# Decoder of two layers on one core: each engine's order of steps from a queue-driven plan in place of one woven list

## Chip, core and metric

One NeuronCore of a Trainium2 chip runs the whole kernel. The metric is the device time of one execution in microseconds (us); the shown time is a median of several executions. All clocks, busy times and waits below come from one profiled execution of the kernel before.

## What is computed

Eight sequences of 256 tokens with 128 channels go through two decoder layers, and every sublayer is added to its input and normalised:

```python
x = _layernorm(x + _L0_attn_ref(x, ...))            # 16 heads of 64, causal softmax attention
x = _layernorm(x + _L0_xattn_ref(x, ctx_512, ...))  # 16 heads of 8: causal self and cross attention, summed
x = _layernorm(x + _L0_ffn_ref(x, ...))             # 64 slots: top-8 routing, a GRU step, slot attention
x = _layernorm(x + _L1_attn_ref(x, ...))            # 16 heads of 64 with rotary positions
x = _layernorm(x + _L1_xattn_ref(x, ctx_512, ...))  # 16 heads of 8, cross attention
x = _layernorm(x + _L1_ffn_ref(x, ...))             # 8 experts, top 2, capacity 512 tokens each
```

## The kernel before

The work is cut into small named steps, and each step issues a few instructions on each engine that takes part in it. An engine runs its own list of steps strictly in order and waits at semaphores; the lists are fixed when the program is built.

- Large attention. `ATT` lists 16 pairs (layer, sequence), each with 8 pairs of heads: 128 units. A unit p is `proj` (queries and keys, L1563), in layer 1 `rope` as well (the halves are swapped by DMAs on SP, L681), `score` (TensorE L1582 to L1593, maxima on VectorE L1159, exponentials on ScalarE L974), `sums` (reciprocals L1165 and the product on GpSimd L848), `v` (L1573), `turn` 0 and 1 (L1602), `vals` (L1613). `score` p waits on TensorE for the exponentials of unit p-1, since the score banks are single. After 8 units `out` (L1627) makes the sublayer's result.
- Small heads. `JOBS` lists 24 jobs (self, cross, last) of 16 heads. A job is `piece` (project L1651, splits "high" and "mid", `store` to DRAM on SP L698), two `stack` loads (L710, L714), 16 `p1` (scores L1673 or L1667, maxima on VectorE L1248), `nm` (maxima turned, split and placed by DMA, L737), 16 `p2` (L1700 or L1694, exponentials on ScalarE L1072), and 4 times `av` (L1714) and `ot` (L1724).
- Chains. `x0`, then 16 `f` steps of the slot network, then a norm and `xT`, one sequence after another; `x1` for layer 1; `m`, the routing for five groups of sequences, whose `send` steps are indirect DMAs of GpSimd.
- The end. Experts (`er` L1836, `eh` L1845, `eo` L1856) for four groups, sent back and fetched again (`back`, L764); sequence 7 goes densely through all 8 experts (`dh` L1870, `do` L1881); `end` sums and normalises.

All other TensorE results go through a ring `G` of six banks, which are taken in TensorE's order. A bank is taken again only when the step that had it six takes ago has been emptied.

The order comes from `weave` (L245): it walks in ticks, six gaps to a unit (`AT`, `unit_steps`), gives out head steps by a credit of 0.52 a gap (0.9 in the first 20 units), and lets each chain go on by one step after a lag of one or two ticks. That gives one list; `steps_of(engine)` (L380) sorts it for each engine after adding offsets by kind of step (`LATE`, L196).

Of the kernel before, what the change touches and what calls it, by code (L numbers as in the profile page):

```python
# [18 lines left out]
NH = 16  # L19
# [135 lines left out]
AT = {"score": 0, "proj": 1, "rope": 1, "v": 3, "turn0": 3, "turn1": 4, "vals": 0, "sums": 5}  # L155
GAPS = 6
SCALAR_TURNS = (1,)
LOOK, ROPE_LOOK = 2, 1
HEADS_PER_GAP = 0.52
FIRST_PER_GAP = 0.9  # L160
FIRST_UNITS = 20
LAST_UNITS = 999
LAST_PER_GAP = 2.0
LAST_LAG = 1
M_LAG = 2
DENSE_LAG = 2
DENSE_START = 16
STORE_LAG = 2
STACK_LAG = 3
MAX_LAG = 6  # L170
STEP_LAG = 2


def unit_steps(i):

    gaps = [[] for _ in range(GAPS)]

    def put(name, p, *step):
        if 0 <= p < NPAIR:
            gaps[AT[name]].append(step)  # L180

    put("score", i, "score", i)
    put("proj", i + LOOK, "proj", i + LOOK)
    if 0 <= i + ROPE_LOOK < NPAIR and ATT[(i + ROPE_LOOK) // NC][0]:
        put("rope", i + ROPE_LOOK, "rope", i + ROPE_LOOK)
    put("v", i - 1, "v", i - 1)
    put("turn0", i - 1, "turn", i - 1, 0)
    put("turn1", i - 1, "turn", i - 1, 1)
    put("vals", i - 2, "vals", i - 2)
    put("sums", i, "sums", i)  # L190
    if 0 <= i + LOOK < NC:
        gaps[0].append(("scale", i + LOOK))
    return gaps


LATE = {"PE": {"out": -0.5, "av": 0.5, "xT": 0.5, "ot": 0.5, "x1": -0.5, "eo": -1}, "DVE": {"score": 0.5, "p1": 0.5, "v": 0.5, "rope": 0.0, "nm": 0.5, "ot": 1.0, "turn0": 0.5, "project": 0.5, "f": 0.5, "sum": 0.0, "sums": 1, "m": 0.5}, "ACT": {"score": 3, "p2": -0.5, "x1": -0.5, "proj": 0.0, "high": -1.0, "turn1": 0, "mid": 0.0, "f": -0.5, "x0": -1, "er": 0.5}, "POOL": {"sums": 1.5, "mid": 1, "norm": 1, "f": 1, "rope": 0.5}, "SP": {"proj": 1, "nm": 1, "stack": 0.5, "context": 0.5}}  # L196
# [5 lines left out]
M_STEPS = ("rl", "top", "struck", "chosen", "seen", "seenb", "pos", "den", "weights", "first", "ranks", "slots") + \  # L202
    tuple(what + str(k) for k in range(TOP) for what in ("where", "what")) + ("into", "copy") + \
    tuple(("send", k, t) for t in range(PT) for k in range(TOP))


def expert_steps():

    steps = [("er", 0)]
    for e in range(NE):  # L210
        steps += [("er", e + 1)] * (e + 1 < NE) + [("eh", e, f) for f in range(FC)]
        steps += [("eo", e - 1, c) for c in range(CC // 2)] * (e > 0)
    return steps + [("eo", NE - 1, c) for c in range(CC // 2)]


def dense_steps(p):

    steps = []
    for e in range(NE):
        steps += [("dh", p, e, h) for h in range(2)] + [("do", p, e - 1)] * (e > 0)  # L220
    return steps + [("do", p, NE - 1), ("end", p, "sum"), ("end", p, "norm")]


ENDS = ((0, "sum"), (1, "sum"), (0, "norm"), (2, "sum"), (1, "norm"), (3, "sum"), (2, "norm"), (3, "norm"))
EXPERT_LAG = 5
EARLY_LAG = 6
# [4 lines left out]
def norm_steps(name):  # L231
    return [("norm", name), ("xT", name)]


def summed(step):

    if step[0] == "out":
        return f"a{step[1]}", step[2]
    if step[0] in ("x0", "x1") and step[2] == "y":
        return step[:2]  # L240
    if step[0] == "f" and step[2] == "yf":
        return "f0", step[1]


def weave():  # L245


    steps, times, done = [], [], {}
    now = 0
    chains = [[[("fill", what) for what in FILLS], lambda: now >= 3, -99],  # L250
              [[("ones rows", s) for s in range(2)], lambda: now >= 1, -99],
              [[("terms", what) for what in ("smean", "c1", "crz")], lambda: now >= GAPS * LOOK + len(FILLS), -99]]

    def put(step):
        steps.append(step)
        done[step] = now

    def since(step, lag):
        return step in done and now >= done[step] + lag

    def chain(items, ready=lambda: True):
        chains.append([list(items), ready, -99])

    for b in range(BATCH):
        chain([("out", 0, b)] + norm_steps(("a0", b)),
              lambda b=b: since(("vals", NC * ATT.index((0, b)) + NC - 1), 1))
        chain([("x0", b, what) for what in ("ysum", "yT", "y")] + norm_steps(("x0", b)) +
              [("f", b, what) for what in F_STEPS] + norm_steps(("f0", b)),
              lambda b=b: since(("ot", NG * JOBS.index(("cross", b)) + NG - 1), STEP_LAG) and
              (b == 0 or ("xT", ("f0", b - 1)) in done))  # L270
        chain([("out", 1, b)] + norm_steps(("a1", b)),
              lambda b=b: since(("vals", NC * ATT.index((1, b)) + NC - 1), 1))
        chain([("x1", b, what) for what in ("yT", "y")] + norm_steps(("x1", b)),
              lambda b=b: since(("ot", NG * JOBS.index(("last", b)) + NG - 1), STEP_LAG))
    for p, items in enumerate(GROUPS):
        wanted = [what for what in M_STEPS if len(what) != 3 or what[0] != "send" or what[2] < NT * len(items)]
        chain([("m", p, what) for what in (wanted if p < ROUTED else WEIGHED)],
              lambda p=p, items=items: all(since(("xT", ("x1", b)), STEP_LAG) for b in items) and
              (p == 0 or ("m", p - 1, "into" if p < ROUTED else "weights") in done))
    chain([("early",)], lambda: since(("out", 0, BATCH - 1), EARLY_LAG))  # L280
    chain([("experts",)], lambda: ("out",) + ATT[-1] in done)
    chain(expert_steps() + [("back",)] + [("end", q, what) for q, what in ENDS], lambda: ("experts",) in done and
          since(("m", ROUTED - 1, ("send", TOP - 1, NT * len(GROUPS[ROUTED - 1]) - 1)), EXPERT_LAG))
    for p in range(ROUTED, len(GROUPS)):
        chain(dense_steps(p), lambda p=p: since(("m", p, "weights"), DENSE_START) and ("experts",) in done and
              (p == ROUTED or ("do", p - 1, NE - 1) in done))
    for n, (k, b) in enumerate(JOBS):
        src = ("a1", b) if k == "last" else ("a0", b)

        def can_load(n=n, src=src):  # L290
            return since(("xT", src), 1) and (n == 0 or ("stack", n - 1, 0) in done) and \
                (n < 2 or ("p2", n - 2, 0) in done)

        chain([("piece", n, what) for what in ("project", "high", "mid", "store")], can_load)
        for hh in range(LOADS):
            chain([("stack", n, hh)], lambda n=n, hh=hh: since(("piece", n, "store"), STORE_LAG) and
                  (n < 2 or ("p2", n - 2, HL * (hh + 1) - 1) in done))
        chain([("nm", n)], lambda n=n: since(("p1", n, NH - 1), 2))
        for q in range(NG):
            chain([("av", NG * n + q), ("ot", NG * n + q)], lambda n=n, q=q: since(("p2", n, HG * q + HG - 1), 2))  # L300

    p1 = [(n, h) for n in range(len(JOBS)) for h in range(NH)]
    p2 = list(p1)
    unit, gap, gaps = -LOOK, 0, unit_steps(-LOOK)
    credit = [0.0, 0.0]
    loaded = 0
    while unit < NPAIR + 3 or p2 or chains:
        first = len(steps)
        if loaded < BATCH and unit >= NC * ATT.index((0, loaded)) - 8:
            put(("load", loaded))  # L310
            loaded += 1
        late = unit >= NPAIR + 3
        if not late:
            mine = gaps[gap]
            blocked = False
            for step in mine:
                if step[0] == "proj" and step[1] % NC == 0:
                    L, b = ATT[step[1] // NC]
                    blocked |= not (since(("xT", ("f0", b)), 1) if L else ("load", b) in done)
                if step[0] == "vals" and step[1] >= NO:  # L320
                    L, b = ATT[(step[1] - NO) // NC]
                    blocked |= ("out", L, b) not in done
            if not blocked:
                for step in mine:
                    put(step)
                gap += 1
                if gap == GAPS:
                    unit, gap = unit + 1, 0
                    gaps = unit_steps(unit)
        due = []  # L330
        for one in [one for one in chains]:
# [4 lines left out]
            if now < last + lag or (last < 0 and not ready()):  # L336
                continue
# [1681 lines left out]
```

How the kernel before makes its waits and increments, by code:

```python
            def swap_halves(g):  # L675
                n = rope_of(g)
                sync.wait_ge(*G.emptied(("qk", g)))
                for there in range(0, P, 32):
                    here = there ^ 32
                    sync.dma_start(swapped[there:there + 32, n % NROPE], raw[here:here + 32, n % NROPE])\
                        .then_inc(*s_swap[n % NROPE].inc(g))
# [1 line left out]
            def load_context(n):  # L684
                o = CTX_JOBS.index(n)
                if o >= 2:
                    sync.wait_ge(*G.filled(("pv", CTX_JOBS[o - 2])))
                sync.dma_start(ctxT[:, o % 2], dram["ctxT"][JOBS[n][1]]).then_inc(*s_ctx[o % 2].inc(n))
# [1 line left out]
            def store_parts(n):  # L691
                sync.wait_ge(*s_po.at((n, "low")))
                if n >= 2:
                    for hh in range(LOADS):
                        sync.wait_ge(*s_stack[n % 2][hh].at(n - 2))
                for w in range(2):
                    sync.dma_start(parts_d[n % 2][w].rearrange("i p n -> p i n"), part[:, :, w])\
                        .then_inc(*s_store[n % 2].inc(n))
# [1 line left out]
            def stack_parts(n, hh):  # L701
                sync.wait_ge(*s_store[n % 2].at(n))
                if n >= 2:
                    sync.wait_ge(*G.filled(("p2", n - 2, HL * (hh + 1) - 1)))
                if n < 2:
                    sync.wait_ge(*s_dv.at(("ones rows", n)))
                q, k = [t[0:STACK, HL * hh:HL * (hh + 1)] for t in stacks[n % 2]]
```

## Time and profile before

| | us |
|---|---|
| median of 3 runs | 1318.17 (1314.44 to 1320.03) |
| the profiled execution | 1312.04 |
| its span, first to last instruction | 1310.3 |
| TensorE busy in it | 1164.5 |
| VectorE / ScalarE / GpSimd busy | 869.2 / 747.8 / 561.8 |

Busy times of engines overlap, so they say which engine is fullest and not what the time is made of. A TensorE instruction takes longer while the granted clock is the lower of its two levels (1.2 GHz in place of 2.4); the clock column of the windows is the mean grant, 1.00 for the upper level and 0.50 for the lower.

### The profile page before, as it was taken

How to read it: one execution, taken by the hardware profiler on the slowest of the kernel's cores; microseconds unless marked ns; L12 is line 12 of the kernel's file. 1: busy time of each engine (PE TensorE's matmuls, PEld its weight loads, DVE VectorE, ACT ScalarE, POOL GpSimd, SP SyncE). 2: the span in 40 equal slices, each digit the busy share in tenths (PEclk: the TensorE clock that was granted, in tenths of full speed). 3: DMA queues.
4: the chain of work that ended last, by engine and by line, in shares of the span. 5: the costliest groups of instructions: out<-in, count | busy, mean ns of one | idle time of the engine just before them, and what ended most of it. 6: DMA issues, size and time to landing. Idle time of an engine off the chain costs nothing.

```text
span 1310.3 us, 28954 instructions
## 1 busy us (share of the span) xinstructions
PE 1164.5 (89%) x10042; PEld 863.8 (66%) x10042; DVE 869.2 (66%) x2504; ACT 747.8 (57%) x2244; POOL 561.8 (43%) x627
## 2 busy tenths in 40 slices
PE   5789999999999999999998999999998997668995
PEld 4567667677776676766776776767665665444784
DVE  4357576768677866867676688689878878372114
ACT  3545665666565666656665556676665665434423
POOL 4332322455234631564223555565555555313441
PEclk9999999999998999999999899999999999865997
DMA  9321211221111311222101333222222221303003
GB/s 244 113 72 38 64 38 32 59 70 48 52 43 52 82 34 38 66 74 59 32 8 39 92 92 85 61 81 63 68 62 58 65 65 41 108 24 85 25 28 89
DMA packets 73502, 83.53 MB, mean 64 GB/s; under 512 B 13475, under 2 KB 54076, under 8 KB 73360
## 3 DMA queue, kind: packets, MB, share of 16 engines
q1 hardware_dynamic: 69088, 73.64, 20.1%
q0 software_dynamic: 2976, 7.70, 2.1%
q8 instruction: 82, 1.34, 0.4%
q14 instruction: 60, 0.49, 0.1%
q10 hardware_dynamic: 1296, 0.36, 0.1%
HBM read 46.11 MB, written 18.67 MB: 49 GB/s over the span
## 4 chain that ended last, share of the span: by engine, by line
PE 59%; DVE 14%; ACT 10%; issue 8%; DMA 4%; POOL 3%; SPq 1%; ACTq 0%; POOLq 0%; DVEq 0%
PE banks L1563 7%; PE banks L1613 7%; ACT hostX L974 6%; PE banks L1714 5%; PE banks L1627 4%; PE banks L1547 4%; PE banks L1593 4%; PE banks L1590 4%; PE banks L1700 3%; PE banks L1602 2%; PE banks L1744 2%; PE banks L1673 2%; DVE nm L1248 2%; PE banks L1845 2%; PE banks L1856 2%
## 5 line engine op out<-in xcount | busy, mean ns | idle before, releaser
L848 POOL TENSOR_TENSOR hostX<-hostX,rsum 128x256 f32<-128x256 f32 (+1 forms) x256 | 207.0, 829 | 295.7 <-DVE rsum L1165 289.2
L1072 ACT ACTIVATE hostP<-banks 128x512 f32<-128x512 f32 (+1 forms) x384 | 215.7, 572 | 99.9 <-PE banks L1700 61.0
L1248 DVE TENSOR_REDUCE nm<-banks 128x2 f32<-128x512 f32 x256 | 173.9, 682 | 54.4 <-PE banks L1673 53.0
L974 ACT ACTIVATE hostX<-banks,nmax 128x128 f32<-128x128 f32 (+1 forms) x512 | 208.2, 431 | 0.0
L1602 PE MATMUL banks<-ident,hostX 128*128 128x128 f32 x768 | 121.3, 276 | 2.2 <-POOL hostX L848 0.9
L1714 PE MATMUL banks<-hostP,va 128*32 128x256 f32 (+1 forms) x1536 | 104.0, 391 | 19.2 <-ACT hostP L1072 17.3
L1613 PE MATMUL banks<-hostX 128*64 128x256 f32 (+1 forms) x1024 | 115.7, 348 | 3.1 <-ACT hostX L983 3.0
L974 ACT ACTIVATION_READ_ACCUMULATOR hostX<-banks,nmax 128x1 f32 x512 | 112.1, 219 | 0.0
L1547 PE MATMUL banks<-mask,identb 128*128 128x128 bf16 x768 | 86.0, 224 | 28.4 <-ACT hostX L974 27.7
L1613 PEld LDWEIGHTS banks<-hostX 128*64 128x64 f32 x1024 | 64.7, 140 | 67.2 <-issue 49.3
L1673 PE MATMUL banks<-hostS 72*128 72x256 bf16 x512 | 99.6, 278 | 9.4 <-DMA hostS<-parts_d 5.8
L840 POOL TENSOR_TENSOR hostX<-hostX 128x512 f32<-128x512 f32 x64 | 81.2, 1269 | 54.4 <-issue 32.9
L1700 PE MATMUL banks<-hostS 75*128 75x256 bf16 x512 | 100.6, 288 | 3.7 <-DVE nm L1248 2.3
L1159 DVE TENSOR_REDUCE nmax<-banks 128x2 f32<-128x256 f32 x128 | 53.8, 421 | 74.3 <-PE banks L1593 73.8
L854 POOL TENSOR_TENSOR rstd<-ve,half 128x2 f32<-128x2 f32 x40 | 28.1, 703 | 157.3 <-DVE ve L1203 133.0
L1602 PEld LDWEIGHTS banks<-ident,hostX 128*128 128x128 f32 x768 | 89.5, 142 | 8.3 <-issue 4.7
L1563 PE MATMUL banks<-xT,w_a_wq 128*128 128x256 f32 x256 | 85.2, 415 | 11.0 <-DMA xb<-in_x 8.3
L1547 PEld LDWEIGHTS banks<-mask,identb 128*128 128x128 bf16 x768 | 60.2, 100 | 46.9 <-ACT hostX L974 40.0
L834 POOL TENSOR_TENSOR hostX<-hostX,w_rope 128x512 f32<-128x512 f32 x64 | 87.5, 1367 | 5.2 <-DMA hostX<-hostX 4.4
L1160 DVE TENSOR_REDUCE nmax<-banks 128x2 f32<-128x512 f32 x128 | 87.1, 680 | 0.0
L1573 PE MATMUL banks<-w_a_wv,xT 128*128 128x128 f32 x512 | 82.2, 283 | 4.1 <-DVE nm L1248 2.5
L1714 PEld LDWEIGHTS banks<-hostP,va 128*32 128x32 f32 x1536 | 43.7, 113 | 56.7 <-issue 34.3
(353 smaller groups left out, 2661.2 us busy)
## 6 DMA issues: line engine op xcount, KB each, us to landing
hostX<-hostX SPq DMA_DIRECT2D x256, 64.0 KB, 2.0
hostS<-parts_d SPq DMA_DIRECT2D x48, 288.0 KB
hostS<-parts_d SPq DMA_DIRECT2D x144, 96.0 KB
parts_d<-part SPq DMA_DIRECT2D x48, 192.0 KB, 2.3
slots_d<-hostP POOLq DMA_DIRECT2D x1, 2080.0 KB, 16.4
hostX<-slots_d SPq DMA_DIRECT2D x8, 260.0 KB, 5.1
sums_d<-hostP POOLq DMA_DIRECT2D x1, 2048.0 KB, 15.1
hostS<-sums_d SPq DMA_DIRECT2D x6, 256.0 KB, 4.7
```

The costliest lines, as they stand in the source:

```text
L834: g.tensor_tensor(out=swapped[:, n % NROPE], in0=swapped[:, n % NROPE], in1=sin, op=ALU.mult)\
L848: ins = g.tensor_tensor(out=here, in0=here, op=ALU.mult, in1=rsum[:, p % 2, t].unsqueeze(2).to_broadcast([P, 2, hi - lo]))
L974: ins = a.activation(probs[:, p % NPR, r, lo:hi], xs[:, r, lo:hi], ACT.Exp, bias=nmax[:, p % 2, t, r:r + 1], accum_out=sums[:, p % 2, t, r ...
L1072: a.activation(px[:, m % NPX, 0:width], G.bank(key)[:, 0:width], ACT.Exp)\
L1248: ins = v.tensor_reduce(nm[:, n % 2, :, h], s.rearrange("p (t n) -> p t n", t=2), AX.X, ALU.max, negate=True)
L1547: return t_.matmul(out, identb[:], m[:], start=first, stop=not first, skip_group_check=True)
L1563: ins = t_.matmul(out_[:, w * SEQ:(w + 1) * SEQ], m[:, c * P:(c + 1) * P], xT[:, b], start=True, stop=True)
L1602: ins = t_.transpose(out_[:, j * P:(j + 1) * P], probs[:, p % NPR, r, j * P:(j + 1) * P], ident[:])
L1613: ins = t_.matmul(out_[HD * r:HD * r + HD, at:SEQ], vv[:, p % NV, kt, HD * r:HD * r + HD], probsT[:, p % NPT, r, lo:hi], start=(kt == 0), ...
L1673: ins = t_.matmul(s[:, t * SEQ:(t + 1) * SEQ], qh[:, halves[t]], kh, start=True, stop=True)
L1700: ins = t_.matmul(s[:, t * SEQ:(t + 1) * SEQ], kh[:, halves[t]], qh, start=True, stop=True)
L1714: ins = t_.matmul(out_[32 * j:32 * j + 32, at:SEQ], vslice(n)[:, kt, c0:c0 + 32], px[:, (HG * q + j) % NPX, lo:hi], start=(kt == 0), stop= ...
```

## The change

The instructions of each step, its tiles and its semaphores stay as they are. `weave`, `unit_steps`, `LATE`, the chain lists and all their lags go. In their place stands `Plan`: each step on each engine is a task with a length in us, the tasks it needs (its semaphore waits, written out again), a due time, and the number of `G` banks that it takes with the tasks that empty them. `Plan.run` plays five engines in time: a task enters its engine's queue when all its needs have ended plus `lands` (0.15 us, more for DMAs), and an engine that is free takes the ready task with the earliest due time for which the ring has a bank. The due time isn't a release: a ready task with a late due time runs when nothing more urgent is ready. The order in which the played engines took their tasks is the order of the program.

```diff
-AT = {"score": 0, "proj": 1, "rope": 1, "v": 3, "turn0": 3, "turn1": 4, "vals": 0, "sums": 5}
-GAPS = 6
-LOOK, ROPE_LOOK = 2, 1
-HEADS_PER_GAP = 0.52
...
-STEP_LAG = 2
...
-def weave():
...
 def steps_of(engine):
 
-    late = sorted(range(len(WOVEN)), key=lambda n: (WOVEN[n][0] + LATE[engine].get(kind(WOVEN[n][1]), 0), n))
-    return [WOVEN[n][1] for n in late]
+RING = 6
+UNIT, JOB = 8.13, 44.9
+FIRST_HEAD, SECOND_HEAD = 38.0, 56.0
+SLACK = {"x": 0.0, "head": 0.0, "chain": -25.0, "route": 49.0, "expert": 2000.0, "dense": 2100.0, "fill": 20.0}
...
+class Plan:
...
+    def run(self):
...
+        def bank_free(n):
+            return n < RING or all(key in ended for key in bank_task[n - RING])
+
+        while events:
+            events.sort()
+            now = events[0][0]
...
+            for engine, keys in ready.items():
+                while keys and busy[engine] <= now + 1e-9:
+                    for one in keys:
+                        key = one[2]
+                        if all(bank_free(taken + k) for k in range(tasks[key]["banks"])):
+                            break
+                    else:
+                        break
+                    keys.remove(one)
...
+                    order[engine].append((now, key[1]))
+                    end = busy[engine] = now + task["length"]
...
+def plan():
...
+    chain = lambda t: t + SLACK["chain"]
...
+    for p in range(NPAIR):
+        L, b = ATT[p // NC]
+        t = UNIT * p + SLACK["x"]
...
+        add(P_, ("score", p), 1.05, [made_qk, before(A_, "score", 1)], t)
+        add(V_, ("score", p), 1.12, [(P_, ("score", p))], t - UNIT)
+        add(A_, ("score", p), 2.55, [(V_, ("score", p)), before(P_, "turn", NPR, 1)], t - UNIT)
...
+        add(P_, ("vals", p), 0.75, [(V_, ("v", p)), (V_, ("turn", p, 0)), (A_, ("turn", p, 1)), older and (P_, older)],
+            t + UNIT, 1, [(A_, ("vals", p))])
...
+    for n, (k, b) in enumerate(JOBS):
+        t = FIRST_HEAD + JOB * n
...
+            add(P_, ("p1", n, h), 0.28 + causal, [(S_, ("stack", n, h // HL)), (V_, ("piece", n, "project")),
+                was(P_, ("nm", n - 2), 2), h and (P_, ("p1", n, h - 1)), not h and was(P_, ("p1", n - 1, NH - 1))],
+                t + JOB * h / NH, 1, [(V_, ("p1", n, h))])
...
+            due = t + SECOND_HEAD + JOB * h / NH
...
+            add(A_, ("p2", n, h), 0.58, [(P_, ("p2", n, h))], due)
...
+        one(A_, f("h"), 0.4, [(P_, f("h"))], t)
...
+        one(V_, f("si"), 0.45, [(P_, f("si"))], t)
...
+    for e in range(NE):
+        add(S_, ("er", e), 0.6, sent + [done, e and (S_, ("er", e - 1))], t + e, lands=3.0)
...
+    def ended(q, needs):
+        add(V_, ("end", q, "sum"), 0.6 * NT * len(GROUPS[q]), needs, 2500.0 + q)
...
+    t = SLACK["dense"]
+    for p in range(ROUTED, len(GROUPS)):
+        for e in range(NE):
+            n = NE * (p - ROUTED) + e
...
+LEAD = 2.46
+ORDER = plan()
...
 def steps_of(engine):
...
+    return [step for _, step in ORDER[engine]]
...
-        norms = [step[1] for _, step in WOVEN if step[0] == "sum"]
+        norms = [step[1] for step in steps_of("DVE") if step[0] == "sum"]
```

`one(...)` adds a chain step with its due time moved by `chain`, 25 us earlier. The route steps `m` have the same form.

## Rows read from the trace of the kernel before

**Rows 1.** The page: busy time of each engine, then TensorE and its granted clock in 40 slices.
```profile
PE 1164.5 (89%) x10042; PEld 863.8 (66%) x10042; DVE 869.2 (66%) x2504; ACT 747.8 (57%) x2244; POOL 561.8 (43%) x627
...
PE   5789999999999999999998999999998997668995
...
PEclk9999999999998999999999899999999999865997
```

**Rows 2.** Windows, six stretches: length, busy us and count per engine, clock, DMA share, GB/s.
```profile
0.00:90.00 90.00, 63.65 (x448) 47.76 (x449) 36.88 (x84) 37.72 (x132) 34.23 (x63) 0.96 0.51 143
90.00:1000.00 910.00, 849.24 (x7776) 634.97 (x7776) 669.02 (x1900) 566.13 (x1754) 399.98 (x426) 0.98 0.21 58
1000.00:1125.00 125.00, 108.58 (x941) 77.99 (x941) 98.57 (x248) 73.32 (x225) 68.17 (x73) 0.96 0.21 54
1125.00:1200.00 75.00, 47.92 (x321) 27.50 (x320) 37.08 (x160) 26.52 (x57) 22.00 (x28) 0.63 0.23 70
1200.00:1280.00 80.00, 80.00 (x475) 61.86 (x476) 13.45 (x53) 34.44 (x57) 32.57 (x34) 0.96 0.15 42
1280.00:1310.30 30.30, 15.08 (x90) 13.76 (x88) 14.19 (x60) 9.64 (x22) 4.83 (x5) 0.74 0.34 95
```

**Rows 3.** Groups of TensorE by line, 90:1125: busy, mean ns, idle before, releasers.
```profile
L1714 PE MATMUL banks<-hostP,va 128*32 128x256 f32 (+1 forms) x1392 | 88.5, 372 | 14.3 <-ACT hostP L1072 12.3 <-DVE nm L1246 1.1 <-DVE hostX L1179 0.4
...
L1547 PE MATMUL banks<-mask,identb 128*128 128x128 bf16 x720 | 81.0, 224 | 14.6 <-ACT hostX L974 13.9
```

**Rows 4.** Windows of ten us each around one fall of the clock, as rows 2.
```profile
390.00:400.00 10.00, 8.33 (x76) 5.71 (x76) 7.72 (x23) 7.25 (x18) 5.21 (x5) 1.00 0.17 43
400.00:410.00 10.00, 9.36 (x58) 7.04 (x59) 5.55 (x16) 3.80 (x12) 4.09 (x4) 0.66 0.27 79
```

**Rows 5.** Timeline of VectorE, 638:647, one step of the slot network.
```profile
639.42 0.23 DVE L1306 TENSOR_SCALAR dnr<-banks 128x64 f32<-128x64 f32 x1 [0.17 <-PE banks L1744]
639.68 0.55 DVE L1307 RECIPROCAL dnr<-dnr 128x64 f32<-128x64 f32 x1
640.27 0.22 DVE L1308 TENSOR_TENSOR siT<-banks,dnr 128x64 f32<-128x64 f32 x1
```

**Rows 6.** Groups of ScalarE with shapes apart, whole span.
```profile
L1015 ACT ACT_TABLE_LOAD x8 | 10.3, 1283 | 0.1
```

**Rows 7.** Timeline of TensorE, 1120:1150: start, length, instruction, [idle before and releaser].
```profile
1121.13 3.84 PE L1627 MATMUL banks<-w_a_wo,hostX 128*128 128x128 f32 x32
...
1136.14 0.60 PE L1700 MATMUL banks<-hostS 75*128 75x256 bf16 x4 [1.01 <-DMA hostS<-nmp]
...
1148.87 1.01 PE L1673 MATMUL banks<-hostS 72*128 72x256 bf16 x4 [5.84 <-DMA hostS<-parts_d]
```

**Rows 8.** The page, costliest groups: first and second scores of the small heads.
```profile
L1673 PE MATMUL banks<-hostS 72*128 72x256 bf16 x512 | 99.6, 278 | 9.4 <-DMA hostS<-parts_d 5.8
...
L1700 PE MATMUL banks<-hostS 75*128 75x256 bf16 x512 | 100.6, 288 | 3.7 <-DVE nm L1248 2.3
```

**Rows 9.** Timeline of the DMA queue SP, 1120:1210.
```profile
1196.95 5.77 SPq L756 DMA_DIRECT2D hostX<-slots_d  x8
```

**Rows 10.** Timeline of all engines, 1270:1311, the last dense steps and the end.
```profile
1283.48 1.89 PE L1870 MATMUL banks<-xT,hostX 128*128 128x256 f32 x8
...
1290.17 1.65 ACT L1005 ACTIVATE xb<-hostS,lg 128x128 f32<-128x128 f32 x4 [11.19 <-DVE lg L1484]
...
1291.72 1.05 ACT L1107 ACTIVATE w_rope<-banks 128x512 f32<-128x512 f32 x2
...
1292.92 3.75 PE L1881 MATMUL banks<-hostX,w_rope 128*128 128x128 f32 x16 [7.55 <-ACT w_rope L1107]
...
1300.69 1.95 PE L1881 MATMUL banks<-hostX,w_rope 128*128 128x128 f32 x16
...
1305.30 0.88 ACT L1005 ACTIVATE xb<-w_f_wihT,lg 128x128 f32<-128x128 f32 x2 [5.60 <-DVE lg L1484]
```

More of the change, by code:

```diff
@@ L1 @@
+from collections import defaultdict
 from contextlib import ExitStack
@@ L152 @@
 )
-AT = {"score": 0, "proj": 1, "rope": 1, "v": 3, "turn0": 3, "turn1": 4, "vals": 0, "sums": 5}
-GAPS = 6
 SCALAR_TURNS = (1,)
-LOOK, ROPE_LOOK = 2, 1
-HEADS_PER_GAP = 0.52
[L160 to L170, printed above, removed]
-STEP_LAG = 2
[L174 to L196, printed above, removed]
 F_STEPS = ("h", "lg", "ex", "si", "gi", "gn", "qkv", "ss", "sp", "spT", "comm", "sy", "syT", "svT", "svo", "yf")
@@ L201 @@
 WEIGHED = ("rl", "top", "struck", "chosen", "seen", "seenb", "pos", "den", "weights")
[L202 to L213, printed above, removed]
@@ L216, in dense_steps @@
[L216 to L226, printed above, removed]
+PLACED = ("first", "ranks", "slots") + tuple(what + str(k) for k in range(TOP) for what in ("where", "what")) + ("into",)
 FILLS = ("ones", "va", "half", "seen", "rtwo", "rl", "onesb", "maskT", "earlier", "blank",
```

369 lines of the change are left out of this document (247 added, 122 removed).

## The prediction

> **What bounds the kernel now.** I read the page first, for the fullest engine: TensorE is busy 1164.5 us, 89% of the span, with VectorE next at 66% [rows 1]. The steps' instructions don't change, so their work stays, and a new order can only win back the time in which TensorE stands still or runs at its lower clock level, or lose more of it. The windows cut the span at the events that matter: first small head, last large attention output (about 1125), expert rows loaded (about 1200), last expert sums (about 1280) [rows 2]. TensorE is idle for 26.4 us in the first 90, for 910.0 - 849.2 = 60.8 and 125.0 - 108.6 = 16.4 in the two stretches to 1125, for 27.1 us to 1200, for nothing to 1280, and for 15.2 us after it. The second loss is the clock. A mean grant of 0.98 over 910 us and 0.96 over 125 us is 18 + 5 = 23 us of full-clock work not done; from 1125 to 1200 the mean is 0.63, so most of that stretch is at the lower level.
>
> What stands ahead of the idle time is in the groups of TensorE for 90:1125. No wait is large. The two largest groups are the small heads' product waiting for exponentials, 14.3 us, and the large scores waiting for the exponentials of the unit before, 14.6 us; of the two, 12.3 and 13.9 us are waits for ScalarE [rows 3]. ScalarE itself is only 57% busy [rows 1]: it is the order of its queue, against TensorE's, that makes these waits. The clock falls behind such stretches: TensorE is busy 8.33 of the ten us before 400, and in the next ten the grant is 0.66 [rows 4].
>
> **What the change does to this, term by term.** The sum is made against the profiled execution's own 1312.0 us.
>
> *Waits on independent streams, 90 to 1125: -37.* The old list gives each stream a fixed phase and moves each kind by one offset for the whole kernel. The plan takes a score or product of small heads when its exponentials have ended in the played engines, and otherwise another ready task. The two groups of 14.3 and 14.6 us are waits of this sort, with other heads and projections at hand; I take both as gone, 28.9 us. The clock loss goes with the idle time that precedes it: 23 x 28.9 / 77.2 = 8.6 us. Together 37.5. The ends are 0, if every wait merely moves, and 77.2 + 23 = 100, if all go. I keep to the two named groups because the remaining 48 us lie in many groups of under 7 us, chain steps and banks, for which no more ready work is certain.
>
> *Chain steps without a lag: +8.* The old list left one or two ticks between steps of a chain, and a tick is about 1.5 us (1125 us for 128 units of six gaps). The plan puts the next step, 25 us "early" by its due time, at the very moment when its need should end. A length that is too short then becomes a wait of TensorE, with all its queue behind it: scores, heads, products. There are 16 such TensorE steps per sequence (two of x0, twelve of f, two turns), 128 in all. One length that is short shows in the trace: "si" of the slot network is priced at 0.45 us on VectorE, and its three instructions take from 639.42 to 640.49, 1.07 us [rows 5], 0.62 too much. Another is the table load of ScalarE ahead of "h", 1283 ns eight times [rows 6], which has no task. That is (0.62 + 1.28) x 8 = 15 us if nothing covers it. I take half, since TensorE itself comes late to many steps. The ends are 0 and 128 x 0.6 = 77 us, if every chain step were as late as "si". The Trainium skill, in "ScalarE: Activation LUTs", section "What ACT_TABLE_LOAD costs", puts a change of tables at 1283 ns for the load and about 1380 ns for a drain, 2.66 us. By its figure this term would be an estimated 8 x 1.4 / 2 = 6 us larger; the trace has the load at 1283 ns, and only 0.1 us of idle time before all eight.
>
> *Small heads moved behind the large attention: -9.* The due times set the two streams' phase. The last product of the large attention is due at 8.13 x 128 = 1041. By then first heads are due up to (1041 - 38) / 44.9 = 22.3 jobs and second heads up to (1041 - 94) / 44.9 = 21.1 jobs. In the old order the first heads of job 22 are all done at that point, and second heads of job 22 start at 1136.14, right behind the last of job 21 [rows 7]. So 0.7 x 16 = 11 first heads and about 13 second heads go from before the last `out` to behind it. A head is two matmuls of each group: 99.6 / 256 and 100.6 / 256, both 0.39 us [rows 8], and 24 x 0.39 = 9.4 us. They land in the stretch with 27.1 us of idle TensorE [rows 2], where TensorE waits 5.84 us for the stacked parts of job 23 [rows 7] (the norm, split, store and stack after the last `out` have no other cover). If that cover didn't exist, they would cost what they save. The ends are -12 and +5.
>
> *Last attention to expert rows, 1125 to 1200: -4.* The chain here is job 22's second heads, x1, two routing groups one behind the other, sends, and at 1196.95 the loads [rows 9]. None of its DMAs or VectorE steps gets shorter; only TensorE's own steps in it do, where the clock is held up by the moved heads. Of 47.9 us of busy time I take a tenth to be on the chain and slow. Ends -12 and +8 (job 22 starts its second heads later, if job 21's lie before them).
>
> *The end: -10.* This one is in the trace as a single wait. The `end` sums of routed groups stand in ScalarE's queue ahead of the dense step's activation, so TensorE finishes its matmuls at 1283.48 + 1.89 = 1285.4, waits 7.55 us for ScalarE (1290.17, then 1291.72) and runs the rest until 1300.69 + 1.78 = 1302.5 [rows 10]. The matmuls behind 1285.4 are four outputs and one pair of hidden products, 17.1 us here and about 3 x 1.78 + 1.72 = 7.1 us at the upper level without the wait. The plan gives experts due 2000 and dense work 2100: the experts run first whenever they are ready, the dense steps fill the gaps and follow, and fetch and `end` sums run in their shadow. That is 17.1 - 7.1 = 10 us. GpSimd's sends and SP's fetch (5 us) are then covered by dense work that the old order had spent earlier. Ends -12 and 0, if the plan's ScalarE order has an `end` step ahead of a dense one again.
>
> *Start: 0.* Up to the first head only one stream has work, and its loop (scores, maxima, exponentials, scores) sets the pace in both orders. Removing the lags could bring the first head 2 us forward; I leave it in the range.
>
> The sum is -37.5 + 8 - 9 - 4 - 10 = -52.5 us, so 1312.0 - 52.5 = 1259.5 for an execution like the profiled one. The median of the shown runs is 1318.2, 0.47% above it, so the forecast as a median is 1265.
>
> **Rivals.**
> - *Most of the waits go.* If the ready-driven order also fills half of the other 48 us and their clock share (14 us), the time is 1265 - 24 - 7 = 1234, with all of it 1203. For it: TensorE has ready heads nearly always, and ScalarE and VectorE are at 57 and 66%. Against it: the ring of six banks, and VectorE at 98.6 of 125 us near the end of the attention [rows 2].
> - *The waits only move.* If lengths and reality differ by as much as a tick's worth of slack, terms one and two come out at zero, and 1312 - 23 = 1289, as a median 1295. If the new phase and the end give nothing either, 1312 to 1318: the plan then writes down about the order that the old list had.
> - *Too tight an order (slower).* Its place is TensorE's in-order queue at the chain steps. Each of 128 steps put in at the very moment of readiness stops everything behind it for as long as the step before is late. At 0.6 us a step, what "si" shows [rows 5], this is +77 us against -60.5 from all other terms, 1328.5, as a median 1335. It decides from an average lateness of 60.5 / 128 = 0.47 us. For it: the short lengths and the missing table loads. Against it: not every chain step is priced as short as "si", and TensorE, which is behind its due times most of the time, arrives late at many of them.
>
> **How the numbers follow.** The forecast's own range, from 1235 to 1295, has a chance of 0.52. Below 1235 (most waits go) 0.13; waits only move, 1295 to 1311, 0.10; within 0.5% of 1318 (1312 to 1325), about what a measurement of this kernel can tell from no change, 0.08; slower by more, 0.17. So faster is 0.52 + 0.13 + 0.10 = 0.75, same 0.08, slower 0.17. The range goes down to 1218, midway in the first rival, and up to 1335, the price of the third.
>
> **What would show it.** In the profile of the changed kernel, the granted clock between 90 and 1125 should be 0.99 or more and TensorE's idle time there under 50 us; the groups of L1714 and L1547 should have a few us of idle time before them, not 14. The last `out` should be near 1070, with second heads of job 21 behind it. Groups of L1744 and L1737 (chain steps) will have more idle time than before: more than 30 us means that the third rival is at work. Dense outputs should follow the last expert output without a wait of 7 us, and the span should end about 8 us after them. I am wrong if the two named groups keep their idle time, if it turns up in other groups of equal size, or if the stretch from the last `out` to the expert rows grows by the work that was moved there.

## The result and the profile after

| us | before | after |
|---|---|---|
| median | 1316.31 (1309.21 to 1320.03, 4 runs) | 1296.34 (1292.77 to 1302.91, 4 runs) |
| ratio of after to before, 95% interval | | 0.9867 (0.9822 to 0.9912) |
| the profiled execution, its span | 1312.0, 1310.3 | 1302.9, 1300.0 |

The kernel is 1.3% faster, where 1318.17 to 1265, 4%, was forecast. The profiled execution of after is the slowest of its four, at a mean granted clock of 0.945; the median over the four is 0.952, the same as over 29 runs of the kernel before. So the profile shows a smaller gain (9 us) than the medians (20 us). Over those 29 runs the time falls by about 8 us for each 0.01 of mean grant, so some 6 of the missing 11 us are that execution's clock. Another 4 are that the profiled execution of before (1312.04) is faster than the median of its four. Against the median of the 29 runs, 1311.37, the change is 1.1% faster.

The page of the kernel after: busy time, then TensorE and its granted clock in 40 slices (against [rows 1]).
```profile
PE 1176.2 (90%) x10042; PEld 874.9 (67%) x10042; DVE 867.2 (67%) x2504; ACT 756.7 (58%) x2244; POOL 569.3 (44%) x627
...
PE   5798999998998999999997998998998898886997
...
PEclk8899999999999899999899999998999999796999
```
Windows of the kernel after, in the stretches of [rows 2] (the last one ends with the span).
```profile
0.00:90.00 90.00, 67.74 (x488) 51.37 (x488) 37.25 (x88) 40.90 (x145) 35.00 (x64) 0.92 0.45 131
90.00:1000.00 910.00, 853.63 (x7646) 640.64 (x7644) 657.63 (x1865) 567.14 (x1726) 403.69 (x424) 0.96 0.21 58
1000.00:1125.00 125.00, 107.76 (x884) 76.71 (x888) 98.43 (x259) 70.84 (x214) 71.06 (x72) 0.91 0.22 60
1125.00:1200.00 75.00, 56.84 (x472) 34.36 (x468) 45.77 (x182) 34.22 (x81) 22.07 (x29) 0.79 0.26 74
1200.00:1280.00 80.00, 80.00 (x502) 62.63 (x495) 16.42 (x59) 33.75 (x58) 32.60 (x34) 1.00 0.21 59
1280.00:1300.00 20.00, 10.21 (x70) 9.16 (x68) 11.75 (x55) 9.82 (x22) 4.89 (x5) 0.92 0.18 52
```
Fixed windows compare different work once the order moves. So I cut both spans at the same events: the first scores of the small heads (p1); the last attention output (3.8 us behind the start of its last matmul); the first use of the expert rows; the end.

| stretch | length before, after | TensorE idle | TensorE busy |
|---|---|---|---|
| start to first p1 | 90.0, 99.9 (+9.9) | 26.4, 22.3 | 63.7, 77.6 |
| heads, to the last `out` | 1038.5, 1045.9 (+7.4) | 79.1, 75.2 | 959.4, 970.7 |
| handover, to the first expert rows | 71.4, 53.1 (-18.3) | 25.2, 16.5 | 46.2, 36.6 |
| end | 110.4, 101.1 (-9.3) | 15.2, 9.8 | 95.2, 91.3 |
| all | 1310.3, 1300.0 (-10.3) | 145.8, 123.8 (-22.0) | 1164.5, 1176.2 (+11.7) |

The gain sits in the handover and the end. The stretch of the heads, on which most of the forecast stood, isn't shorter. The busy time grows with the same 10042 matmuls. In the first two stretches together it is 25.2 us longer and the idle time 8.0 shorter, for nearly the same number of matmuls (9195 after 9172) at a lower clock (0.92 and 0.96 after 0.96 and 0.98 in the first two windows). In the last two stretches the busy time is 13.5 shorter, at a higher clock.

Groups of TensorE by line, 90:1125. First three of the kernel before: the turns of the probabilities, a norm's turn, and one product of the slot network.
```profile
L1602 PE MATMUL banks<-ident,hostX 128*128 128x128 f32 x705 | 112.6, 277 | 2.2 <-POOL hostX L848 0.9 <-DVE yl L1274 0.5 <-DVE xb L1193 0.4
L1636 PE MATMUL banks<-ident,xa 128*128 128x128 f32 x70 | 14.3, 287 | 3.6 <-DVE ys L1274 1.2 <-DVE first_e L1417 0.8 <-DVE xa L1210 0.8
L1744 PE MATMUL banks<-snT,w_f_wq 128*32 128x64 f32 x16 | 2.3, 227 | 0.4 <-DVE snT L1319 0.4
```
The same of the kernel after, where L1717, L1751 and L1859 are these three, and L1829 and L1662 are L1714 and L1547 of [rows 3]:
```profile
L1717 PE MATMUL banks<-ident,hostX 128*128 128x128 f32 x686 | 120.3, 286 | 11.6 <-DVE hostX L1294 4.4 <-DVE nm L1363 4.3 <-POOL hostX L963 2.2
L1829 PE MATMUL banks<-hostP,va 128*32 128x256 f32 (+1 forms) x1356 | 87.7, 377 | 4.4 <-ACT hostP L1187 2.3 <-DVE nm L1363 2.1
L1662 PE MATMUL banks<-mask,identb 128*128 128x128 bf16 x712 | 79.4, 222 | 4.6 <-ACT hostX L1089 4.6
L1751 PE MATMUL banks<-ident,xa 128*128 128x128 f32 x68 | 14.7, 300 | 10.7 <-DVE xa L1325 8.0 <-DVE rsum L1280 1.4 <-DVE nm L1361 0.6
L1859 PE MATMUL banks<-snT,w_f_wq 128*32 128x64 f32 x16 | 2.2, 221 | 7.8 <-DVE snT L1434 4.3 <-DVE den L1388 3.4
```
The two named waits did what the forecast asked, 28.9 to 9.0 us. But the idle time of 90:1125, summed over all groups, is 73.8 us after 77.9. Summing all groups by kind and by the engine that ended the wait:

| idle us of TensorE, 90:1125 | before | after |
|---|---|---|
| small heads' product and large score mask | 28.9 | 9.0 |
| turns of probabilities (L1602, L1717) | 2.2 | 11.6 |
| chain steps | 20.8 | 34.7 |
| other | 26.0 | 18.5 |
| ended by ScalarE | 41.6 (60 waits) | 14.5 (28) |
| ended by VectorE | 29.5 (41) | 53.9 (57) |

The longest of these waits are for VectorE. Waits of TensorE by cause, after, 90:1125 (total, times, longest):
```profile
PE banks L1751 <- DVE xa L1325: 8.0, 5, 5.3
PE banks L1662 <- ACT hostX L1089: 4.6, 9, 1.2
PE banks L1717 <- DVE hostX L1294: 4.4, 2, 3.7
PE banks L1859 <- DVE snT L1434: 4.3, 4, 1.5
```
The wait of 5.3 us can be followed. Timeline of GpSimd (POOL), VectorE and TensorE around 712:
```profile
709.33 0.97 POOL L1024 DMA_INDIRECT slots_d<-xa,slot_i  x1 [0.30 <-issue]
710.61 0.97 POOL L1024 DMA_INDIRECT slots_d<-xa,slot_i  x1 [0.31 <-issue]
711.59 0.75 POOL L969 TENSOR_TENSOR rstd<-ve,half 128x2 f32<-128x2 f32 x1
712.31 1.61 POOL L963 TENSOR_TENSOR hostX<-hostX,rsum 128x256 f32<-128x256 f32 x2
...
712.38 1.89 DVE L1325 TENSOR_SCALAR xa<-xb,mv,rstd 128x128 f32<-128x128 f32 x2 [4.04 <-POOL rstd L969]
...
714.41 0.66 PE L1751 MATMUL banks<-ident,xa 128*128 128x128 f32 x2 [5.27 <-DVE xa L1325]
```
The sends of a routing group stand in GpSimd's list ahead of a norm's `rstd`. The plan prices a send at 1.05 us; they start 1.28 apart (709.33, 710.61). VectorE's queue waits 4.04 us for `rstd`, and all of TensorE's behind the norm's turn waits 5.27. Eight sends stand there, so their price is short by 8 x 0.23 = 1.8 us in all. Another part is the pair of L1325 itself: it takes 1.89 us, where the median of one is 0.342, while GpSimd's L963 runs (712.31 to 713.92). That the sends' price put the norm too early is my reading; no run changed it alone, and the two parts together don't make up the 5.27.

At the start, TensorE's timeline has a wait that the kernel before doesn't have, and SP's shows its load (L781 and L782 are `load`, the last lines of the startup's list).
```profile
51.52 1.22 PE L1678 MATMUL banks<-xT,w_a_wq 128*128 128x256 f32 x2 [6.26 <-DMA xb<-in_x]
```
```profile
32.62 1.48 SPq L835 DMA_DIRECT2D w_m_b<-in_m_b  x1
34.15 1.29 SPq L781 DMA_DIRECT2D xT<-in_xT  x1
35.48 1.24 SPq L782 DMA_DIRECT2D xb<-in_x  x1
```
The projection of unit 8 needs the x of sequence 1. The plan lets that load open at 35 and counts on it about 4 us later. It is issued on SP behind the weights and lands at 51.5, 16 us after its issue. In the old order the same load was behind the weights too, was issued later and landed within 3 us, at 47.4; `proj` 8 came at 50.08 and didn't wait. SP's timeline of the kernel before:
```profile
44.51 0.43 SPq L667 DMA_DIRECT2D xb<-in_x  x1
```

The last `out` and the handover, TensorE's timeline after (compare [rows 7]). L1846 at 1165.32 turns the result of job 22's heads.
```profile
1138.58 3.74 PE L1742 MATMUL banks<-w_a_wo,hostX 128*128 128x128 f32 x32
...
1143.67 0.49 PE L1815 MATMUL banks<-hostS 75*128 75x256 bf16 x3 [0.48 <-DMA hostS<-nmp]
...
1165.32 0.41 PE L1846 MATMUL banks<-ident,yl 128*128 128x128 f32 x2 [0.72 <-DVE yl L1389]
...
1180.23 0.17 PE L1941 MATMUL banks<-chosenb,earlier 128*128 128x8 bf16 x1 [3.00 <-DVE seenb L1503]
...
1187.69 3.15 PE L1815 MATMUL banks<-hostS 75*128 75x256 bf16 x14 [5.18 <-DMA hostS<-nmp]
...
1198.94 0.60 PE L1951 MATMUL banks<-ident,hostX 128*128 128x128 f32 x4
```
No heads were moved behind the attention: ahead of the last `out` stand 23.0 jobs of first heads and 21.8 of second heads, in the kernel before 22.9 and 21.8. What is new is behind it. The second heads of job 22 run at once, the last two routing groups follow (1162 and 1180), and job 23's heads run between and after them (1167 to 1177, and from 1187.69), where the old order had waits of 5.84 us for the parts of job 23, 4.7 for a routing step (`first_e`) ahead of the next norm's turn, and 3.9 for the expert rows one after another. Job 22 is the one that the last routed group needs. In the kernel before its result is turned here:
```profile
1167.80 0.41 PE L1731 MATMUL banks<-ident,yl 128*128 128x128 f32 x2 [1.49 <-DVE yl L1274]
```
That is 39.3 us behind the end of the heads' stretch, against 19.5 in the kernel after. From this turn to the expert rows it is 32.1 us before and 33.6 after. So the whole 18.3 us lies in how soon job 22's second heads are through.

The last dense outputs, after (compare [rows 10]).
```profile
1282.73 1.95 PE L1996 MATMUL banks<-hostX,w_rope 128*128 128x128 f32 x16
1284.51 1.95 PE L1996 MATMUL banks<-hostX,hostS 128*128 128x128 f32 x16
1286.30 1.89 PE L1985 MATMUL banks<-xT,hostX 128*128 128x256 f32 x8
1290.28 2.02 PE L1996 MATMUL banks<-hostX,w_rope 128*128 128x128 f32 x16 [2.09 <-ACT w_rope L1222]
```
The wait of 7.55 us is gone. A smaller one, again behind `end` steps of ScalarE, is left.

### The profile page after: what moved, and what is told of

Same layout as the page of the kernel before. It is cut to its first block, busy times and chain, and to the rows that moved or that the text cites. A ratio compares the mean times of both kernels' runs of the same rounds, so it can differ in the third digit from the quotient of the medians.

```text
span 1300.0 us, 28948 instructions
## 1 busy us (share of the span) xinstructions
PE 1176.2 (90%) x10042; PEld 874.9 (67%) x10042; DVE 867.2 (67%) x2504; ACT 756.7 (58%) x2244; POOL 569.3 (44%) x627
## 4 chain that ended last, share of the span: by engine, by line
PE 65%; DVE 15%; ACT 5%; SPq 5%; issue 4%; DMA 3%; POOL 2%; POOLq 0%; ACTq 0%; DVEq 0%
PE banks L1678 7%; PE banks L1728 6%; PE banks L1829 6%; PE banks L1717 5%; PE banks L1742 4%; PE banks L1815 4%; PE banks L1688 3%; PE banks L1662 3%; PE banks L1708 3%; PE banks L1859 3%; PE banks L1705 3%; DVE nm L1363 3%; PE banks L1788 3%; PE banks L1971 2%; PE banks L1960 2%
## 5 line engine op out<-in xcount | busy, mean ns | idle before, releaser
L963 POOL TENSOR_TENSOR hostX<-hostX,rsum 128x256 f32<-128x256 f32 (+1 forms) x256 | 211.0, 845 | 320.7 <-DVE rsum L1280 305.3
L1187 ACT ACTIVATE hostP<-banks 128x512 f32<-128x512 f32 (+1 forms) x384 | 207.7, 569 | 68.0 <-PE banks L1815 37.2
L1717 PE MATMUL banks<-ident,hostX 128*128 128x128 f32 x768 | 133.8, 286 | 14.7 <-POOL hostX L963 5.3
L949 POOL TENSOR_TENSOR hostX<-hostX,w_rope 128x512 f32<-128x512 f32 x64 | 90.1, 1408 | 56.0 <-DMA hostX<-hostX 51.5
L1717 PEld LDWEIGHTS banks<-ident,hostX 128*128 128x128 f32 x768 | 90.7, 146 | 34.9 <-issue 18.9
L1098 ACT ACTIVATE hostX<-banks 128x384 f32<-128x384 f32 x128 | 62.8, 491 | 87.9 <-PE banks L1717 87.1
L1788 PE MATMUL banks<-hostS 72*128 72x256 bf16 x512 | 104.0, 291 | 6.1 <-DVE nm L1363 2.8
L1089 ACT ACTIVATION_READ_ACCUMULATOR hostX<-banks,nmax 128x1 f32 x512 | 108.5, 212 | 0.0
L1829 PE MATMUL banks<-hostP,va 128*32 128x256 f32 (+1 forms) x1536 | 101.6, 384 | 5.0 <-ACT hostP L1187 2.9
L1274 DVE TENSOR_REDUCE nmax<-banks 128x2 f32<-128x256 f32 x128 | 53.6, 419 | 77.7 <-PE banks L1708 77.1
L1728 PEld LDWEIGHTS banks<-hostX 128*64 128x64 f32 x1024 | 65.9, 141 | 55.1 <-issue 27.4
L955 POOL TENSOR_TENSOR hostX<-hostX 128x512 f32<-128x512 f32 x64 | 81.3, 1270 | 47.9 <-issue 32.7
L1678 PE MATMUL banks<-xT,w_a_wq 128*128 128x256 f32 x256 | 85.8, 419 | 15.5 <-DMA xb<-in_x 15.2
L1662 PE MATMUL banks<-mask,identb 128*128 128x128 bf16 x768 | 85.4, 223 | 7.2 <-ACT hostX L1089 7.1
L1287 DVE COPY hostX<-banks 128x384 f32<-128x384 f32 x128 | 70.5, 550 | 24.5 <-PE banks L1717 23.7
L1125 ACT ACTIVATE og<-banks 128x256 f32<-128x256 f32 x96 | 37.0, 386 | 78.7 <-PE banks L1829 78.5
```

Of the source, the lines that this page charges most:

```text
L963: ins = g.tensor_tensor(out=here, in0=here, op=ALU.mult, in1=rsum[:, p % 2, t].unsqueeze(2).to_broadcast([P, 2, hi - lo]))
L1089: ins = a.activation(probs[:, p % NPR, r, lo:hi], xs[:, r, lo:hi], ACT.Exp, bias=nmax[:, p % 2, t, r:r + 1], accum_out=sums[:, p % 2, t, r ...
L1187: a.activation(px[:, m % NPX, 0:width], G.bank(key)[:, 0:width], ACT.Exp)\
L1662: return t_.matmul(out, identb[:], m[:], start=first, stop=not first, skip_group_check=True)
L1678: ins = t_.matmul(out_[:, w * SEQ:(w + 1) * SEQ], m[:, c * P:(c + 1) * P], xT[:, b], start=True, stop=True)
L1717: ins = t_.transpose(out_[:, j * P:(j + 1) * P], probs[:, p % NPR, r, j * P:(j + 1) * P], ident[:])
```

## The experiments

The first four ran beside 29 runs of the kernel before (median 1311.37), the next four beside 7 (1310.39). Ratios are to those, with 95% intervals.

**Only the end's queue in the old order.** The kernel before, with the `end` steps of VectorE and ScalarE sorted behind the dense ones.
```diff
-LATE = {... "DVE": {... "m": 0.5}, "ACT": {... "er": 0.5}, ...}
+LATE = {... "DVE": {... "m": 0.5, "end": 7}, "ACT": {... "er": 0.5, "end": 9}, ...}
```


> The kernel before with one edit: the end sums and norms of the routed groups stand 7 ticks later on VectorE and 9 later on ScalarE, behind most of the dense steps, as in the new plan. Theory A (all of the plan's gain in the profile is the end: from the expert rows' arrival to the last instruction it took 110.4 us before and 101 after, while both kernels reach the expert rows at 1199 to 1200 us): the wait of 7.55 us of the dense outputs goes, the last stretch shrinks by 8 to 10 us, ratio 0.992 to 0.994, the time about 1307. Rival (the end was only one part, and the runs' medians, 1.3% apart, show a gain ahead of it too that the profile hides): the same edit, but then the new plan's kernel must be 8 us or more below this one. If the end isn't it: ratio 1.000.

Measured: 1307.3 (12 runs), ratio 0.9973 (0.9942 to 1.0004), less than theory A gave. The last stretch goes from 110.4 to 107.0 us. One wait of the same kind is left, for the dense pair before it:
```profile
1288.30 3.75 PE L1881 MATMUL banks<-hostX,hostS 128*128 128x128 f32 x16 [4.60 <-ACT hostS L1107]
```
So this edit took 2.95 us off the wait of 7.55 and 3.4 off the stretch, with no gain in the median that stands clear of zero. The change leaves 2.09 of that wait: 5.5 us less. The other 3.8 of its 9.3 us are busy time, at a mean grant of 0.98 after 0.90 in this stretch. Why the clock is higher there no run took apart; the change also puts experts before dense work.

**A margin on all chain steps.** The plan, with TensorE's chain and routing steps ready 1.0 us later.
```diff
-                        ready_at[other] = max(ready_at[other], end + task["lands"])
+                        late = MARGIN if other[0] == "PE" and other[1][0] in ("x0", "x1", "xT", "f", "m") else 0.0
+                        ready_at[other] = max(ready_at[other], end + task["lands"] + late)
...
+MARGIN = 1.0
```


> The new plan, with TensorE's chain steps (x0, x1, xT, f, m) held back in the played engines by 1.0 us after their needs end; all instructions as they are. Theory A (a chain step put in at the moment of readiness makes TensorE wait): the idle time ahead of the chain groups between 90 and 1125 us falls from 35 us to under 15, and the time falls by 5 to 20 us, to 1277 to 1291. Rival B (VectorE and ScalarE are late everywhere, and the chain steps are only where it shows): the idle time moves to turns, scores and products of heads, total idle in the stretch stays at 70 us or more, time within 0.3% of 1296. Rival C (longer chains feed the jobs later): slower by 10 us or more, as the plan itself is 26 us longer when played.

Measured: 1315.14 (12 runs), ratio 1.0016 (0.9986 to 1.0047): the whole gain is gone. Chain idle in 90:1125 falls from 34.7 to 27.4 us, all idle there rises from 73.8 to 79.3, and the handover is 72.2 us long, as before the change. The heads' stretch is 12.3 us shorter than in the change and the handover 19.1 longer.

**Measured lengths.** The plan with its chain and routing steps on VectorE and ScalarE, and the small heads' `ot` on VectorE, nearer the lengths of the trace; nothing else. Three of the changed lengths:
```diff
-        one(A_, f("h"), 0.4, [(P_, f("h"))], t)
+        one(A_, f("h"), 1.75, [(P_, f("h"))], t)
...
-        one(V_, f("si"), 0.45, [(P_, f("si"))], t)
+        one(V_, f("si"), 1.07, [(P_, f("si"))], t)
...
-        one(V_, f("gi"), 0.45, [(A_, f("gi"))], t)
+        one(V_, f("gi"), 0.95, [(A_, f("gi"))], t)
```


> The new plan, with the lengths of the chain steps on VectorE and ScalarE as the trace shows them (si 1.07 for 0.45, the table load ahead of h, sy 1.1 for 0.5 and so on; routing steps too). Theory A (short lengths cause the new waits): chain groups' idle time falls from 35 us to under 18, time down 5 to 20 us. Rival B (the lateness isn't in the mean lengths but in their spread and in contention): idle time ahead of chain groups stays above 25 us, time within 0.4%. Rival C (a phase that the old constants were fitted to is lost): slower.

Measured: 1304.54 (12 runs), ratio 0.9940 (0.9908 to 0.9972), not faster than the change itself (0.9867). Chain idle 34.7 to 32.2, all idle 73.8 to 73.7. Its median granted clock is 0.9445 over 12 runs, where the kernel before has 0.952. Truer lengths of these steps bring nothing, as rival B said of the idle time.

**The x of sequence 1 loaded ahead of the later weights.** On SP's queue only.
```diff
+            load(1)
             for name in REST:
...
-                if what == "load" and step[1] > 0:
+                if what == "load" and step[1] > 1:
```


> The new plan, with the load of sequence 1 issued ahead of the later weights (it is issued at 34 us and lands at 51, and the projection of unit 8 waits 6.26 us for it). Theory A (the start counts in full): the wait goes, time down by 4 to 7 us. Rival B (the first heads depend on the first sequence's chain and TensorE catches up by 80 us, where it is busy 20.0 of 20 us): the wait goes and the time stays within 2 us.

Measured: 1286.72 (6 runs), ratio 0.9791 (0.9745 to 0.9838). The first p1 is at 91.7 us, after 99.9, and the later stretches are as in the change (1044.6, 53.6, 101.0): 8.2 of the profile's 9.1 us lie in the first stretch. TensorE doesn't stop at unit 8, whose projection now starts at 44.78:
```profile
44.45 0.49 PE L1718 MATMUL banks<-ident,hostX 128*128 128x128 f32 x3
44.78 0.60 PE L1679 MATMUL banks<-xT,w_a_wq 128*128 128x256 f32 x2
```
All six of its times are below the four of the change, though the two ratios' intervals just overlap (0.9745 to 0.9838 and 0.9822 to 0.9912). It is the base of the last four.

**The margin on the first layer's chains alone, and on the later ones alone.** `held(step)` takes the place of the list of kinds.
```diff
+    return step[0] in ("x0", "f") or (step[0] == "xT" and step[1][0] in ("a0", "x0", "f0"))
```


> The new plan with the early load of x, and TensorE's chain steps of the first layer alone (x0, f and the turns of a0, x0, f0) held back by 1.0 us in the played engines. In the run with every chain step held back the stretch from the first head to the last large output was 12 us shorter than in the new plan, and the stretch from there to the expert rows 19 us longer. Theory A (the two belong to different chains): here the first stays shorter, about 1034 us against 1045, and the second stays near 54 us; the time is 8 to 14 us below the early load alone, ratio to the kernel before about 0.970. Rival B (the shorter stretch was the phase moved against the last outputs): both move together again, ratio 0.979 to 0.990.

Measured: 1283.68 (4 runs), ratio 0.9809 (0.9751 to 0.9866), no different from its base. The heads' stretch is 1023.7 us, shorter as theory A said, but the handover is 61.9 after 53.6, where theory A had it near 54: both moved together. Chain idle falls from 34.4 to 20.3 us, as low as in the kernel before, and the total goes from 74.3 to 76.6; the small heads' first scores alone go from 7.4 to 18.1.
```diff
+    return step[0] in ("x1", "m") or (step[0] == "xT" and step[1][0] in ("a1", "x1"))
```


> The complement: the new plan with the early load, holding back only x1, the routing steps and the turns of a1 and x1 by 1.0 us. Theory A: the stretch from the last large output to the expert rows grows from 54 us by 10 us or more, as with all steps held back, and the one before it stays at 1045; ratio 0.987 or more. Rival B: the handover stays at 54 to 58 us, ratio 0.979 to 0.983.

Measured: 1287.57 (4 runs), ratio 0.9808 (0.9774 to 0.9841). The handover is 61.1 us after 53.6. But it was 61.9 in the run before this one, where routing has no lag, so the two runs don't show that the routing's lag is what lengthens it. The long stretch, which has few of the steps held back here, came out at 1031.8 after 1044.6 (1023.7 in the run before), in one profile each and at mean clocks of 0.950, 0.948 and 0.960. How far such a stretch moves when the order changes for no reason was not measured: no run changed a constant without meaning.

**Less work on VectorE.** Are these waits there because VectorE is too full? p1's maxima over half of their columns; the other half is left out, the order stays. The jobs over the context (the `else` branch) are cut in the same way.
```diff
-                    v.tensor_reduce(nm[:, n % 2, 0, h:h + 1], s[:, 0:P], AX.X, ALU.max, negate=True)
-                    ins = v.tensor_reduce(nm[:, n % 2, 1, h:h + 1], s[:, P:3 * P], AX.X, ALU.max, negate=True)
+                    v.tensor_reduce(nm[:, n % 2, 0, h:h + 1], s[:, 0:P // 2], AX.X, ALU.max, negate=True)
+                    ins = v.tensor_reduce(nm[:, n % 2, 1, h:h + 1], s[:, P:2 * P], AX.X, ALU.max, negate=True)
```


> The new plan with the early load; the maxima of the small heads' first scores are taken over half of the columns, which leaves out part of the work and about 100 us of VectorE's 867. Theory A (between the first head and the last large output TensorE's idle time is VectorE's lateness; 54 of 74 us of its waits are for VectorE): the waits for VectorE fall under 30 us, the clock loss with them, and the stretch shortens by 25 to 50 us; ratio 0.94 to 0.96. Rival B (the order fixes the waits, and any engine is late somewhere): total idle time stays above 60 us and the ratio above 0.970.

Measured: 1274.1 (4 runs), ratio 0.9713 (0.966 to 0.9767). VectorE is busy 781.0 us after 866.8. TensorE's idle time in 90:1125 goes from 74.3 to 71.9, its waits for VectorE from 53.2 to 47.5 (theory A: under 30), and the longest waits are the same ones. The heads' stretch is 1023.9 us after 1044.6; in the first margin run it was as short (1023.7) with all the work in place, so this can't be put down to the smaller work.
```profile
PE banks L1752 <- DVE xa L1326: 9.2, 6, 5.3
PE banks L1663 <- ACT hostX L1090: 4.7, 9, 1.2
```

**Less work on GpSimd.** Its product of probabilities and reciprocals over half the columns; the rest of the product is left out.
```diff
-                for t, (lo, hi) in enumerate(((0, P), (P, 3 * P))):
+                for t, (lo, hi) in enumerate(((0, P // 2), (P, 2 * P))):
```


> The new plan with the early load; GpSimd's product with the reciprocal sums covers half of the columns, which leaves out part of the work and about 90 us of GpSimd's 569. Theory C (VectorE is late because its instructions with two SBUF operands stand still while a GpSimd instruction runs: the same product of the slot network takes 225 ns in one place and 1308 in another): the long ones get rarer, waits for VectorE fall by 15 us or more, ratio 0.955 to 0.97. Rival: GpSimd's load doesn't matter for VectorE, only its own latency in the loop of a unit shrinks by 0.7 us: waits for VectorE stay at 50 us, ratio 0.975 to 0.98.

Measured: 1277.05 (4 runs), ratio 0.9724 (0.9691 to 0.9756). GpSimd is busy 487.8 us after 569.5, TensorE's idle time in 90:1125 is 70.6, its waits for VectorE 48.3 after 53.2 (theory C: a fall of 15 us or more). The ratio lies between what the two theories gave.

By the ratios, against the base's 0.9791, taking 86 us off VectorE brings 0.8% (10 us) and 82 us off GpSimd 0.7% (9 us), and they leave 97% and 95% of the idle time where it was. The intervals of both overlap the base's (0.9745 to 0.9838), so even these gains are not clear. The amount of work in these two steps is then not what makes TensorE's waits. That it is the steps' place in the lists is what remains, and the margins, which change the places, also left the sum where it was; no run shows an order in which the waits go.

## Why the prediction was right or wrong

The direction was right. The time lies in the wide range (1218 to 1335) but just outside the forecast's own 1235 to 1295, 31 us above the 1265; a gain of 4% was forecast and 1.3% came. Of the terms:

- *Waits on independent streams, -37.5: this is the step that failed.* "I take both as gone" was right for the two groups (-19.9 of 28.9 us), but I booked them as if the rest would stay: 9.4 us came back at the turns and 13.9 at chain steps, and the idle time of the stretch fell by 4.1 us. The releasers went from ScalarE to VectorE (-27.1 and +24.4). It is the mechanism of the second rival, "the waits only move", to which I gave 0.10. That its 1295 is so near 1296.34 is luck: it takes start and heads at 0 and the rest at -23, and the profile has +17.3 and -27.6. What I had for "other work at hand" was TensorE's; I hadn't asked how late VectorE's and GpSimd's lists would be at the places where TensorE's new list counts on them. Across the ten profiles, with margins, truer lengths, an earlier load and less work among them, the idle time of 90:1125 is between 70.6 and 79.9 us. The length of the heads' stretch says less: with all the work in place it is 1023.7 to 1045.9 us in the six profiles of planned orders, and 1038.5 before, so its +7.4 is within what such edits move it by.
- *The clock share within it, 8.6 us, failed too.* The mean grant of 90:1000 went from 0.98 to 0.96 with slightly less idle time; over the eight profiles of planned orders the clock loss of the heads' stretch, from mean grants of 0.98 to 0.95, is 20.5 to 52.3 us, for 20.8 before. So less idle time did not bring the clock back. Why the loss is mostly larger stays open. Over the whole span the median grant is the same in both (0.952); in the profile the last stretches run at a higher one.
- *Chain steps without a lag, +8:* +13.9 in the profile, of the right sign and within the ends. The third rival's threshold of 0.47 us a step was far off: 13.9 / 128 = 0.11. "Si" and the table load, which I put forward as the causes, aren't: with measured lengths the chain idle fell by only 2.5 us. And the margin, which does take the idle away (34.4 to 20.3), doesn't make the kernel faster, since the waits turn up elsewhere.
- *Heads moved behind the attention, -9: wrong, 0.* I worked it out from due times, though the text on the change says that a due time isn't a release. Ready heads ran ahead of it, and the last `out` came at 1138.58 and not near 1070. The 1070 doesn't even follow from my own terms, which take 37.5 - 8 + 9 = 38.5 us off the 1121 of before and give 1083.
- *Last attention to expert rows, -4:* -18.3. I held the chain to be fixed and asked only how fast TensorE's share of it was. The plan changed the order along it: job 22's result is turned 19.8 us sooner behind the last `out`. With lags on every chain the gain is gone (72.2 us), with lags on either part of them the handover is 61.9 and 61.1, so which lag costs what stays open.
- *The end, -10:* -9.3. Size and cause were right in the main: I had 7.55 us of wait and 2.5 of clock, and the profile has 5.5 us less of that wait (2.09 is left) and 3.8 less busy time at the higher clock. The span ends 1300.0 - (1290.28 + 2.02) = 7.7 us after the last dense output, as forecast (8).
- *Start, 0: missed, +9.9.* I considered only TensorE's loop there. The x of sequence 1 stands behind the weights on SP in both orders, but the new list comes to it sooner, and it took 16 us to land instead of 3. Why it took so long no run shows. 8.2 of the 9.9 came back with the early load.

Together: the heads' stretch was to give 37.5 - 8 + 9 = 38.5 us and took 7.4, the start 0 and took 9.9, and the two stretches behind the last `out` were to give 4 + 10 = 14 and gave 27.6.

## What to carry to other kernels

When lists of in-order engines are reordered at equal work, don't book the largest waits as gone: ask of each what the next late releaser is, and book a gain only where a wait stands alone on the path. Here the gains came at the handover and the end, where little other work is left. A planned list is as good as its model of the other queues: here a load behind weights on SP cost 8 us, while corrected lengths of many small steps brought nothing. A margin on every chain's steps gave back the whole gain, and a margin on a part of them took idle time away from the chain steps and brought no time.

## What the runs showed of the hardware

A VectorE instruction on two SBUF tensors can take nearly six times as long when GpSimd works. Timeline of the kernel after: the same 128x64 form takes 1.28 and 1.30 us here and 0.22 once GpSimd's instruction has ended.
```profile
999.87 1.28 DVE L1432 TENSOR_TENSOR snT<-w_f_slotsT,gn 128x64 f32<-128x64 f32 x1
1001.18 1.30 DVE L1433 TENSOR_TENSOR snT<-snT,rz 128x64 f32<-128x64 f32 x1
1002.52 0.22 DVE L1434 TENSOR_TENSOR snT<-snT,gn 128x64 f32<-128x64 f32 x1
...
1001.15 1.26 POOL L955 TENSOR_TENSOR hostX<-hostX 128x512 f32<-128x512 f32 x1
```
Of the eight instructions of L1433 the shortest is 224 ns, the median 426, the longest 1303; in the kernel before the same line (L1318) has 224, 225 and 1308. The VectorE instruction ends with GpSimd's, 1002.48 and 1002.41. It is a length that no fixed price in a plan can hold. The Trainium skill, in "SBUF — State Buffer", section "SBUF: two separate sides", says that GpSimd and a VectorE instruction with two SBUF inputs share one pair of ports, which whoever starts first holds for its whole instruction. This trace agrees: GpSimd's started 0.03 us ahead, and the ends are 0.07 us apart.

The table load of ScalarE, in the kernel before, is 1.28 us and nothing more at this place: it starts 0.02 us after the activation ahead of it ends, and the next one starts 0.01 us after it.
```profile
630.72 0.60 ACT L955 ACTIVATE hostX<-banks 128x512 f32<-128x512 f32 x1 [3.80 <-PE banks L1563]
631.34 1.28 ACT L1072 ACT_TABLE_LOAD   x1
632.63 0.60 ACT L1072 ACTIVATE hostP<-banks 128x512 f32<-128x512 f32 x1
```
The Trainium skill, in "ScalarE: Activation LUTs", section "What ACT_TABLE_LOAD costs", adds about 1380 ns of drain. This trace doesn't agree: no drain is seen on either side of the load, so the measured 1283 ns stands as its price.
